# Stationary operands of two small TensorE steps widened from 24 and 64 columns to 128

## What was changed

`max_parts` grows from 24 to 128 columns, of which columns 24 to 127 hold zeros, and `max_T` takes all 128 as its stationary operand and writes 128 partitions of PSUM. `c_last` grows from 64 to 128 columns per tile of tokens: the two groups of heads stay in the last 64, and the first 64 hold zeros. `back_transpose` writes 128 partitions too. Two memsets by GpSimd near the start set the zeros. What ScalarE copies out afterwards (24 rows, and the last 64) is as before. Here `P` is 128, `PARTS * UNIT` is 24, `GH * HD` is 32.

```diff
@@ gpsimd, start of the program
             last = nc.gpsimd.memset(d["grp_ones"][first:first + QG, first:first + QG], 1.0)
             chain.link(last)
+        chain.link(nc.gpsimd.memset(d["max_parts"][:], 0.0))
+        chain.link(nc.gpsimd.memset(d["c_last"][:], 0.0))
         nc.gpsimd.memset(consts_probe[:], 0.0).then_inc(d["ids_ready"], 1)
@@ attention
-    max_parts = sb("max_parts", [P, 2, PARTS * UNIT], BF16)
+    max_parts = d["max_parts"] = sb("max_parts", [P, 2, P], BF16)
@@ max_T
-            nc.tensor.matmul(ps[0:PARTS * UNIT, bank_of("max", u, 0), 0:P],
+            nc.tensor.matmul(ps[:, bank_of("max", u, 0), 0:P],
                              max_parts[:, u % 2, :], d["id_neg"][:],
                              start=True, stop=True).then_inc(maxT_done, 1)
@@ feed_forward
-    c_last = sb("c_last", [P, T, 2, GH * HD])
+    c_last = d["c_last"] = sb("c_last", [P, T, P // (GH * HD), GH * HD])
+    LAST_PLACE = P // (GH * HD) - 2
@@ normalise
-            nc.vector.tensor_tensor(c_last[:, first:first + n // GH, group, :].rearrange(...),
+            nc.vector.tensor_tensor(c_last[:, first:first + n // GH, LAST_PLACE + group, :].rearrange(...),
@@ back_transpose
-                last = nc.tensor.matmul(ps[ROWS, BACK[pair], P * v:P * v + P],
+                last = nc.tensor.matmul(ps[:, BACK[pair], P * v:P * v + P],
                                         c_last[:, UPTO * pair + v].rearrange("p g c -> p (g c)"), d["id32"],
                                         start=True, stop=True, skip_group_check=True)
```

More of the change, by code:

```diff
@@ L1062, in normalise @@
             chain.link(nc.vector.reciprocal(over, heads[:, :, HD]))
-            nc.vector.tensor_tensor(c_last[:, first:first + n // GH, group, :].rearrange("p t (h e) -> p t h e", e=HD),
+            nc.vector.tensor_tensor(c_last[:, first:first + n // GH, LAST_PLACE + group, :].rearrange("p t (h e) -> p t h e", e=HD),
                                     heads[:, :, 0:HD].rearrange("p (t h) e -> p t h e", h=GH),
```

## The computation

```python
# per head: S = 512 tokens, head_dim 8
scores = einsum('bhqd,bhkd->bhqk', q, k) / sqrt(8) + rel_bias
attn = softmax(scores)                  # needs the maximum of each row
ctx  = einsum('bhqk,bhkd->bhqd', attn, v)
x = x + ctx @ wo.T                      # x was layer-normed before q, k, v
gate, up = split(layernorm(x) @ ternary(w_gate_up).T)
x = x + rms_norm(silu(gate) * up) @ ternary(w_proj).T
```

## Where the time went without the edit

| | us |
|---|---|
| median of 3 executions | 192.44 (192.4 to 192.55) |
| time of the profiled execution | 192.44 |
| its span, slowest core | 190.7 (cores: 189.1 to 190.7) |
| PE busy / share | 180.7 / 95% |
| DVE busy / share | 144.8 / 76% |
| ACT busy / share | 108.6 / 57% |
| POOL busy / share | 106.5 / 56% |
| `max_T` products (L865), 16 | 3.6, 224 ns each |
| `back_transpose` products (L1206), 8 | 1.3 |

### Profiler output for the unedited kernel

The page is one execution under the profiler, slowest core; times in us unless marked ns, Lnnn a source line. Parts: engine busy times, 40 slices in busy tenths (PEclk is TensorE's granted clock), DMA queues, the critical chain, the costliest instruction groups (busy, mean ns, idle before and its releaser), DMA issues.

```text
span 190.7 us, 4002 instructions; the slowest of 8 cores (189.1 to 190.7 us)
## 1 busy us (share of the span) xinstructions
PE 180.7 (95%) x1413; PEld 80.7 (42%) x1413; DVE 144.8 (76%) x384; ACT 108.6 (57%) x169; POOL 106.5 (56%) x175
## 2 busy tenths in 40 slices
PE   4989988999999999999999999999999999999992
PEld 1734524333223223323323223233223658888881
DVE  2859957899999989999999999998990697224222
ACT  3135111467587588588588588667698124642430
POOL 5710735155476797798798988779400024333341
PEclk9999999999999999999999999999999999999997
DMA  5759346427624207217226233001000000001001
GB/s 130 207 35 174 97 125 171 149 29 267 196 85 122 62 33 203 74 50 207 70 60 200 80 107 95 29 3 62 27 5 0 0 3 0 0 0 55 3 2 55
DMA packets 9093, 15.60 MB, mean 82 GB/s; under 512 B 1544, under 2 KB 5937, under 8 KB 9073
## 3 DMA queue, kind: packets, MB, share of 16 engines
q1 hardware_dynamic: 7697, 11.63, 22.0%
q0 software_dynamic: 944, 3.41, 6.5%
q10 hardware_dynamic: 432, 0.30, 0.5%
HBM read 10.72 MB, written 3.67 MB: 75 GB/s over the span
## 4 chain that ended last, share of the span: by engine, by line
PE 75%; DMA 10%; DVE 6%; issue 2%; ACT 2%; POOL 1%; SPq 1%; POOLq 0%; DVEq 0%; ACTq 0%
PE ps L860 15%; PE ps L909 14%; PE ps L879 14%; PE ps L1247 7%; PE ps L888 7%; PE ps L1260 6%; DVE ps L771 3%; DMA ext_scr<-ext 3%; DMA toep<-ext_scr 3%; PE ps L1219 2%; DMA k_op<-parts_scr 2%; DMA parts_scr<-split 2%; PE ps L271 2%; PE ps L916 1%; PE ps L639 1%
## 5 line engine op out<-in xcount | busy, mean ns | idle before, releaser
L771 DVE CUSTOM_DVE_ANT_0 ps<-ps,toep 128x512 f32<-128x512 f32 x128 | 85.8, 714 | 7.3 <-PE ps L860 7.0
L812 ACT ACTIVATE probs<-ps 128x1024 f32<-128x1024 f32 x64 | 65.1, 1022 | 27.2 <-PE ps L888 27.1
L860 PE MATMUL ps<-k_op,q_op 72*128 72x512 bf16 x120 | 42.0, 384 | 1.1 <-DMA k_op<-parts_scr 1.1
L879 PE MATMUL ps<-q_op,k_op 123*128 123x512 bf16 x128 | 38.4, 381 | 0.4 <-ACT probs L812 0.3
L909 PE MATMUL ps<-probs,v_st 128*16 128x512 f32 x256 | 33.5, 593 | 0.0
L860 PEld LDWEIGHTS ps<-k_op,q_op 72*128 72x128 bf16 x120 | 9.9, 96 | 30.4 <-DVE row_max L771 11.5
L888 PE MATMUL ps<-near_t,hot 96*32 96x160 bf16 (+2 forms) x512 | 20.7, 232 | 0.0
L888 PEld LDWEIGHTS ps<-near_t,hot 96*32 96x32 bf16 x512 | 8.6, 94 | 25.1 <-issue 25.1
L733 POOL CAST max_parts<-row_max 128x8 bf16<-128x8 f32 x16 | 6.5, 406 | 21.7 <-DVE row_max L771 21.7
L1106 DVE TENSOR_TENSOR probs<-probs,ps 128x256 f32<-128x256 f32 x16 | 6.7, 420 | 15.3 <-PE ps L1247 13.7
L771 DVE DVE_READ_ACCUMULATOR2_ANT row_max<- 128x1 f32 x128 | 18.2, 142 | 0.0
(11 more groups left out here) (129 smaller groups left out, 238.5 us busy)
## 6 DMA issues: line engine op xcount, KB each, us to landing
q_op<-parts_scr SPq DMA_DIRECT2D x8, 288.0 KB
k_op<-parts_scr SPq DMA_DIRECT2D x24, 96.0 KB
w_raw<-in_w_gu POOLq DMA_DIRECT2D x4, 512.0 KB, 6.0
parts_scr<-split SPq DMA_DIRECT2D x12, 128.0 KB, 4.0
ctx_scr<-ctx_sb SPq DMA_DIRECT2D x6, 256.0 KB, 4.5
w_raw<-in_w_p POOLq DMA_DIRECT2D x2, 512.0 KB, 6.0
wqk<-in_wqk_t SPq DMA_DIRECT2D x2, 384.0 KB, 7.0
x_sb<-in_x SPq DMA_DIRECT2D x2, 256.0 KB, 3.6
```

The costliest lines, as they stand in the source:

```text
L771: nc.vector.tensor_tensor_reduce(out=ps[:, bank, :], in0=ps[:, bank, :], in1=toep[:, P * qt:P * qt + S][:, ::-1], scale=1.0, scalar=-3.0e3 ...
L812: nc.scalar.activation(probs[:, T * pair + kt], ps[:, bank:bank + 2, :], ACT.Exp).then_inc(exp_done, 1)
L860: nc.tensor.matmul(ps[:, bank_of("tile", u, i), :], q_op[0:QK_ROWS, head, P * qt:P * qt + P], k_op[0:QK_ROWS, head, :], start=True, stop=T ...
L879: last = nc.tensor.matmul(ps[:, shift_bank(u, kt) + s, :], k_op[0:ALL_ROWS, head, P * kt:P * kt + P], q_op[0:ALL_ROWS, head, :], start=Tru ...
```

## On the chip

About level: a run takes 0.42% less time than it did.

| | before | after |
|---|---|---|
| median, us | 192.44 (192.2 to 192.58, 5 runs) | 191.78 (191.61 to 191.98, 5 runs) |
| ratio after/before | | 0.9958, 95% interval 0.9937 to 0.9978 |
| time of the profiled execution, us | 192.44 | 191.78 |
| its span, slowest core, us | 190.7 | 190.0 |

The change makes the kernel 0.66 us faster (by the interval of the ratio, 0.4 to 1.2 us). Ratios leave out two executions in the experiments, of 217.66 and 220.54 us, in which four cores ran at a granted clock of 0.82 to 0.98.

What follows compares the result with a forecast made beforehand. TensorE was taken to set the pace in attention, with VectorE close behind at 18.93 of 20 us. From 192.44, 1.0 for attention and 0.1 for the back products were subtracted, giving 191.3 us, range 190.2 to 192.6.

Steps and rivals of the forecast that it cites:

- the main mechanism: Attention, maxima product: at 128 columns like both neighbours, its weight load runs under the product before; slot 0.25 to 0.10-0.15 us.
- all 16 units gain, and VectorE keeps half of it: Attention: 0.10 to 0.15 us in each of 16 units, 1.6 to 2.4 us; about half let through, 1.0 us.
- The back transposition: After attention: projection load about 0.1 us earlier, up to 0.07 lost per call; both calls together gain 0.1 us.
- The memsets: Near the start: the two memsets fall in an idle stretch of GpSimd; no term in the sum.
- The opposite outcome: Whole kernel: column count not the cause, maxima slots paced by VectorE's bank, longer memsets disturb the start; 192.9 us, slower 0.08.
- its worry: Slower case: wider loads only add time, 0.01 us sixteen times in attention and 0.07 twice in the back products.

## Review

### Why the prediction was right in the total and wrong in its shares

The forecast was 191.3 us, with a range of 190.2 to 192.6, and 0.70 for faster; 191.78 us was measured, ratio 0.9958 (0.9937 to 0.9978). The direction and the main mechanism were right, two of the terms were not what they were said to be.

**The main cause of the gain.** The change is faster because of the small product that transposes the row maxima. In these kernels TensorE hides a weight load behind the running matmul only if the two have the same width of columns, where 16, 24 and 32 count as one width and 64 and 128 as two others. Each switch between 24 or 32 columns and 128 costs about 0.09 us of exposed load. Where the maxima product stood between two 128-column products, widening it took both switches away: from the first of the two score tiles ahead of it to the product behind it, the time fell from 0.69 to 0.52 us. That is the mechanism the prediction named. With the maxima product alone widened the kernel took 191.76 us (ratio 0.9942), with the back transposition alone 192.69 us (1.0006). The Trainium skill says under "TensorEngine Tiling (Array Packing)", section "Key Properties", that changing the tiling mode, and not just the tile, drains TensorE, and its section "Available Configurations" lists column widths of 128, 64 and 32. The gaps agree: a maxima product of 64 columns had one of its own on both sides, also towards the 32-column near bias with which 24 columns had none (0.17 us from its start to the near bias, against 0.01). That kernel was slower than either (ratio 1.0060), with about 1.0 us from the gaps and 0.6 from the collision told below.

**The step that failed: all 16 units gain, and VectorE keeps half of it.** The prediction gave each of 16 units 0.10 to 0.15 us and then let half through, because VectorE was busy for 18.93 of 20 us. In truth nine units can gain. Six of them gained 0.17 to 0.20 us each; in the other three TensorE stood waiting ahead of the product with either width, and they gained 0.08 to 0.09. The remaining seven have a narrow neighbour (the 32-column near bias in six, the 16-column values in one). In five of these the switch only moved (0.84 against 0.83 us from the product ahead to the score tile behind the near bias), the fourth unit lost 0.16 us and the last 0.07. With those seven put back to 24 columns the ratio stayed at 0.9945. In the steady part VectorE kept almost nothing: five units between 128-column products, at 0.17 to 0.19 us each, make 0.88 of the 0.97 us that the stretch from the 5th to the 15th maxima product lost, and only behind its first product was 0.1 us taken back, where TensorE waits for a bank that VectorE frees. The two errors, too many places and half passed through, nearly cancelled; that the total came out close is in part luck. The neighbours were to be read from the timeline for each kind of unit; the prediction read one.

**What it did not see: the collision of VectorE and GpSimd.** Faster maxima shifted two quantisation steps against each other at about 54 us. GpSimd's product then started 0.17 us ahead of VectorE's comparison on every core, and the comparison took 1.54 instead of 0.69 us. TensorE waited there. With GpSimd made to wait for the comparison the changed kernel took 191.14 us (ratio 0.9912), and its time from the first score tile to the 5th maxima product was 0.59 us shorter. So the wider operands give 0.97 us when neither kernel collides (157.17 against 156.20 us from the first score tile to TensorE's end), and the collision takes 0.59 us of it back. The kernel before had it too, on two of eight cores in its profile and at 0.74 us each, which is why the loss against it is smaller than 0.59 us. The same wait in the kernel before, ratio 0.9991 (0.9975 to 1.0007), leaves open how much smaller.

**The back transposition: 0.1 us forecast, 0.04 measured.** Its loads of 128 f32 columns take 191 ns instead of 136, the four products end 0.06 us later, and ScalarE and VectorE wait for that end; the forecast had up to 0.07 for this. The projection's load behind them starts 0.14 us earlier, and what that gives back is hardly more than was lost: from the first transposition behind attention to that of x it is 7.39 instead of 7.43 us.

**The memsets**, 0.32 and 0.69 us of GpSimd at about 11 us, cost nothing that can be seen. They lie ahead of the first score tile, whose start differs by 1.5 us from core to core anyway, so that a small cost there is not excluded.

**The opposite outcome** that the prediction named, 192.9 us if the count of columns was not what delayed the load, is refuted by the timelines: the wider load started 0.08 us earlier behind its neighbour, and with it the kernel was faster. For the back transposition alone its worry was half right: the wider load does cost what was said, and just about what it wins.

### What to carry to other kernels

Look at the widths of stationary operands in the order in which TensorE takes them. Here every switch between the widths up to 32, 64 and 128 exposed a load, so a small product wants the width of both its neighbours, or a place among its like, and widening it halfway was worse than leaving it. Widths between these were not run. Count the places by their neighbours, not by the line. And after a gain on one engine of a tightly interleaved kernel, compare the durations of all VectorE and GpSimd instructions with before. Here two of them overlapped in both kernels, but GpSimd's lead grew from at most 0.02 to 0.17 us; that made VectorE the one held up on every core, and gave back more than half.

### What the runs showed of the hardware

- **Width classes.** 24 columns ran beside 32 and 16 without a gap, 64 beside neither 32 nor 128. From the load before to the load behind, one switch costs 0.08 to 0.12 us, in either direction. Two narrow products overlap besides: a product of 32 columns starts 0.007 us after one of 24, where one of 128 starts 0.055 to 0.067 us after another of 128.
- **Load times do not rise with columns throughout.** Medians for bf16: 88 ns for 24 columns, 106 for 64, 96 for 128. For f32: 136 ns for 64 columns and 191 for 128. The Trainium skill, "TensorE: Matmul & The Clock Gate", section "Weight-path perf modes — Fast Weight Load (FWL) and DoubleRow", says that a faster load is used with 128 weights and a type other than FP32. These medians fit that: 128 columns load quicker than 64 in bf16, and slower in f32.
- **VectorE and GpSimd hold each other up.** VectorE's comparison takes 0.69 us alone and GpSimd's product 1.15. In 24 cases, over the cores of three kernels, the two began within 22 ns of one another. Where GpSimd was at most 10 ns ahead, VectorE took 0.69 us and GpSimd 1.70 to 1.71; where it was 12 ns ahead or more, VectorE took 1.68 to 1.69 and GpSimd 1.15 to 1.16. Both kinds occur among the cores of one execution. With GpSimd 0.16 to 0.19 us ahead it was always VectorE that took longer, by 0.83 to 0.86 us. In all these cases the pair is done about 1.70 us after its first start, little less than the 1.84 of one after the other. The Trainium skill, "SBUF — State Buffer", section "Who interferes with whom", says that a VectorE instruction with two inputs in SBUF contends with GpSimd's reads, and that issue order decides who blocks. The durations here agree: VectorE's comparison reads two SBUF tensors, and ends 0.55 us after GpSimd's product when it comes second. Within 10 ns the starts in the profile do not tell the order of issue.
